# Reordering the second output projection, the turns and two powers around a Toeplitz convolution

### What is the reference?

```python
x = layernorm(x + attn0(x))                       # out = groupnorm(heads) @ Wo
kv = einsum('bhil,bhjl->bijhl', ctx, ctx)
y  = irfft(rfft(kv) * rfft(ssm_kernel))[..., :L] + kv * D
x  = layernorm(x + einsum('bijhl,bhil->bjhl', y, x))
x  = layernorm(x + experts(x))                    # 8 experts, top 2
...
```

### What was edited?

The second output projection waits for each of its normalised parts instead of for all; it stands in front of heads 13 to 15 instead of 14 and 15, and the turn of the first sequence behind it. The residual of the first sequence goes in front of the second turn, and two filler matmuls are dropped. VectorE weighs two parts instead of one before it normalises the second sequence, with the parts of the first sequence in another order. GpSimd raises both variances of the norm behind the convolution before the low part of expert 2, instead of one on each side of it. ScalarE's order of calls is as before.

```diff
--- before.py
+++ after.py
@@ -614,9 +614,8 @@
     def act_normalise(act, b):
         act.wait_ge(affine_done, 4 * b + 4)
         for j in range(NJ):
-            last = nc.scalar.activation(yT[:, b, j, :], oT_ps[b][:, j * T:(j + 1) * T], ACT.Identity,
-                                        bias=shift[:, b, j:j + 1], scale=scale[:, b, j:j + 1])
-        last.then_inc(y_done[b], 1)
+            nc.scalar.activation(yT[:, b, j, :], oT_ps[b][:, j * T:(j + 1) * T], ACT.Identity,
+                                 bias=shift[:, b, j:j + 1], scale=scale[:, b, j:j + 1]).then_inc(y_done[b], 1)
 
     def pe_average(pe, b):
         if b == 0:
@@ -631,8 +630,8 @@
             pe.wait_ge(env["X_in"], 16)
         pe.wait_ge(affine_done, 4 * b + 1)
         ln["residual"](out_ps[b][:, 0:D], b)
-        pe.wait_ge(y_done[b], 1)
         for j in range(NJ):
+            pe.wait_ge(y_done[b], j + 1)
             last = nc.tensor.matmul(out_ps[b][:, 0:D], yT[:, b, j, :], wo[:, j, :],
                                     start=False, stop=(j == NJ - 1))
         last.then_inc(multiplied, 1)
@@ -671,7 +670,7 @@
     halved = m.sem("c0_halved")
     summed = m.sem("c0_summed")
 
-    PARTS = [(b, lb, half) for b in range(B) for lb in range(LB) for half in range(2)]
+    PARTS = [(0, 0, 0), (0, 1, 0), (0, 0, 1), (0, 1, 1), (1, 0, 0), (1, 0, 1), (1, 1, 0), (1, 1, 1)]
 
     def sync_context(sp):
         sp.dma_start(C[:, :, :, :].rearrange("p m t b -> p (m t b)"), inp["c0_ctx"]).then_inc(c_in, 16)
@@ -1979,8 +1978,8 @@
             ln["pool"](pool, LN_ATTN0, 1)
             mo["pool_router"](pool)
             ln["pool"](pool, LN_CONV0, 0)
+            ln["pool"](pool, LN_CONV0, 1)
             mo["pool_low"](pool, 2)
-            ln["pool"](pool, LN_CONV0, 1)
             mo["pool_power"](pool)
             mo["pool_low"](pool, 3)
             mo["pool_exp"](pool)
@@ -2082,9 +2081,10 @@
             ln["dve_stats"](dve, LN_ATTN0, {0: (o0["multiplied"], 1)})
             ln["dve_normalise"](dve, LN_ATTN0, 0)
             ln["dve_stats"](dve, LN_ATTN0, {1: (o0["multiplied"], 2)})
-            cv["dve_weigh"](dve, 0)
+            for n in range(2):
+                cv["dve_weigh"](dve, n)
             ln["dve_normalise"](dve, LN_ATTN0, 1)
-            for n in range(1, 6):
+            for n in range(2, 6):
                 cv["dve_weigh"](dve, n)
             cv["dve_halve"](dve, 1, 0)
             for n in range(6, 8):
@@ -2151,14 +2151,13 @@
             convolve(8, 11)
             o0["pe_average"](pe, 1)
             o0["pe_multiply"](pe, 0)
-            convolve(11, 14)
+            convolve(11, 13)
             o0["pe_multiply"](pe, 1)
             ln["pe"](pe, LN_ATTN0, 0)
-            convolve(14, HC)
+            convolve(13, HC)
+            cv["pe_residual"](pe, 0)
             ln["pe"](pe, LN_ATTN0, 1)
-            keep_clock(2)
-            for b in range(B):
-                cv["pe_residual"](pe, b)
+            cv["pe_residual"](pe, 1)
             for b in range(B):
                 for lb in range(LB):
                     cv["pe_sum"](pe, b, lb)
```

### What did one profiled run look like?

The page is one execution under the profiler, slowest core; times in us unless marked ns, Lnnn a source line. Parts: engine busy times, 40 slices in busy tenths (PEclk is TensorE's granted clock), DMA queues, the critical chain, the costliest instruction groups (busy, mean ns, idle before and its releaser), DMA issues.

```text
span 209.9 us, 4179 instructions; the slowest of 8 cores (205.0 to 209.9 us)
## 1 busy us (share of the span) xinstructions
PE 193.0 (92%) x1378; PEld 170.2 (81%) x1378; DVE 155.5 (74%) x386; ACT 110.5 (53%) x367; POOL 113.8 (54%) x126
## 2 busy tenths in 40 slices
PE   7589999989989699999998999999999998989991
PEld 7445666666969699999997999999999997877890
DVE  0454799975459539767858699998999978679854
ACT  2044779886632074336432596777688765146020
POOL 3087476776470629828824368766867882126202
PEclk9985999999999999999999999999999999999998
DMA  5973996000659970582920525988989100000001
GB/s 127 265 186 103 249 283 230 1 0 3 186 187 164 358 291 0 131 301 38 323 114 0 178 75 156 293 207 300 269 230 311 46 2 5 0 0 3 0 0 50
DMA packets 18423, 29.74 MB, mean 142 GB/s; under 512 B 2753, under 2 KB 7394, under 8 KB 18402
## 3 DMA queue, kind: packets, MB, share of 16 engines
q1 hardware_dynamic: 18402, 29.47, 47.5%
HBM read 29.18 MB, written 0.29 MB: 140 GB/s over the span
## 4 chain that ended last, share of the span: by engine, by line
PE 62%; DVE 14%; DMA 10%; POOL 5%; issue 3%; SPq 2%; ACT 1%; POOLq 0%; DVEq 0%
PE scores L92 17%; DMA a_wv_raw<-in_a_wv 6%; PE scores L493 5%; PE bank L1010 5%; DMA p_w<-in_a_w 4%; PE bank L350 4%; PE bank L1407 3%; PE scores L81 3%; PE scores L1909 2%; DVE c_weighted L736 2%; PE scores L1378 2%; PE scores L485 2%; POOL ln_rstd L188 2%; PE scores L715 2%; PE scores L636 2%
## 5 line engine op out<-in xcount | busy, mean ns | idle before, releaser
L425 ACT ACTIVATE a_probs<-scores,a_negmax 128x128 f32<-128x128 f32 x64 | 22.5, 378 | 8.0 <-DVE a_negmax L432 8.0
L1169 POOL TENSOR_TENSOR a_w_lo<-a_w_full,a_w_hi 128x512 fp32r<-128x512 f32 x16 | 21.2, 1324 | 5.1 <-ACT a_w_hi L1159 5.1
L188 POOL TENSOR_TENSOR ln_rstd<-ln_var_eps,minus_half 128x1 f32<-128x1 f32 x12 | 7.0, 585 | 30.8 <-DVE ln_var_eps L136 30.8
L853 POOL TENSOR_TENSOR m_w_lo<-m_w_raw,m_w_hi 128x1024 fp32r<-128x1024 f32 x8 | 19.0, 2379 | 7.6 <-ACT m_w_hi L845 7.1
L415 POOL TENSOR_TENSOR a_scaled<-a_probs,a_factor 128x1024 f32<-128x1024 f32 x8 | 17.4, 2181 | 9.4 <-DVE a_factor L462 9.4
L1241 POOL TENSOR_TENSOR a_normed<-a_probs,a_recip 128x256 f32<-128x256 f32 x16 | 11.4, 710 | 18.0 <-DVE a_recip L1302 18.0
L1262 ACT ACTIVATE a_probs<-scores,a_negmax 128x128 f32<-128x128 f32 x32 | 11.5, 364 | 14.7 <-DVE a_negmax L1291 14.7
L1144 DVE TENSOR_TENSOR a_w_full<-a_w_raw 128x512 f32<-128x512 f32 x16 | 16.6, 1040 | 0.1
L1909 PE MATMUL scores<-ones 128*128 128x128 f32 x104 | 15.1, 295 | 1.1 <-DVE ones L2059 1.1
L1909 PEld LDWEIGHTS scores<-ones 128*128 128x128 f32 x104 | 14.1, 210 | 1.5 <-DVE ones L2059 1.1
L350 PE MATMUL bank<-p_xT,p_w 128*128 128x128 f32 x80 | 12.2, 303 | 3.2 <-DMA p_w<-in_a_w 3.2
(11 more groups left out here) (267 smaller groups left out, 617.8 us busy)
## 6 DMA issues: line engine op xcount, KB each, us to landing
a_w_raw<-in_a_w SPq DMA_DIRECT2D x16, 512.0 KB, 5.7
m_w_raw<-in_m_w SPq DMA_DIRECT2D x8, 512.0 KB, 6.2
a_wv_raw<-in_a_wv SPq DMA_DIRECT2D x8, 512.0 KB, 6.4
a_o_raw<-in_a_wo SPq DMA_DIRECT2D x16, 256.0 KB, 4.2
c_toep<-c_rows_dram SPq DMA_DIRECT2D x1, 2048.0 KB, 11.7
m_w_down<-in_m_down SPq DMA_DIRECT2D x8, 256.0 KB, 4.8
p_w<-in_a_w SPq DMA_DIRECT2D x5, 256.0 KB, 6.6
n_wo<-in_a_wo SPq DMA_DIRECT2D x1, 512.0 KB, 4.9
```

Of the source, the lines that this page charges most:

```text
L425: nc.scalar.activation(probs[:, k % 3, r, :], s_all[k % 2][:, r * T:(r + 1) * T], ACT.Exp, bias=negmax[:, k % 2, r:r + 1], accum_out=sums[ ...
L853: nc.gpsimd.tensor_tensor(w_lo[:, e % RING, :, :], w_raw[:, e % RAW, :, :], w_hi[:, e % RING, :, :].bitcast(F32), ALU.subtract).then_inc(w ...
L1169: nc.gpsimd.tensor_tensor(w_lo[:, h % RING, :, :], w_full[:, h % 2, :, :], w_hi[:, h % RING, :, :].bitcast(F32), ALU.subtract).then_inc(wl ...
```

### What were the times without the change?

| | us |
|---|---|
| median of 3 runs, slowest core | 210.76 (210.23 to 211.52) |
| the profiled execution, its own time | 211.72 |
| span of its slowest core (core 3) | 209.9 |
| spans of the other cores | 205.0 to 209.4 |
| busy on that core: TensorE matmul | 193.0 (92%) |
| VectorE | 155.5 (74%) |
| ScalarE | 110.5 (53%) |
| GpSimd | 113.8 (54%) |

### What happened to the run time?

The kernel now needs 0.57% less time.

The kernel takes 209.38 us after the change (median of 19 runs, 208.55 to 210.97) and 210.87 us before it (19 runs), 1.49 us less. The ratio of the two is 0.9943 with a 95% interval of 0.9923 to 0.9964, which is 1.2 us less, with an interval of 0.8 to 1.6 us. Ratios here compare fast runs alone, since some executions, of the kernel before too, are slower (one took 227.56 us, with a granted clock of 0.86 on its slowest core), and so they are not the quotients of the medians. The forecast was 209.5 us.

A forecast was written before the change was run, and what follows sets the result against it. The prediction took one chain through several engines, from second output projection to first expert matmul, as the bound, with GpSimd's queue the largest term; -1.35 + 0.1 = -1.25 us, kept by the expert stage, gave 209.5 us, range 208.4 to 210.8.

The forecast's parts named there:

- The main cause: GpSimd, norm behind the convolution: second square root power starts near 70.5 instead of 71.86, ahead of the 2.35 us subtraction; 1.35 us removed.
- The front part: Second projection, turns, weighing and sums, in front of GpSimd's second power: together put at +0.1 us.
- Its first link: Second output projection starts one head earlier: 0.43 + 0.22 = 0.65 us.
- ScalarE's copy of the first turned sequence: Behind the store of heads 12 and 13: copy moves from 60.17 to about 60.8, first weighing with it, by 0.65 us.
- the later second turn: TensorE, in front of the sums: its delay is paid for by losing two filler matmuls and the first residual there.
- TensorE pace the sums: Sums in front of the second normalisation: TensorE sets their pace, 32 instructions in 3.74 us, back to back.
- Two smaller statements: GpSimd's subtraction ends about 0.55 us later without holding the matmuls; TensorE idles about 1 us longer before the second turn.
- the forecast's slow side: Without fillers, granted clock may halve before the second turn; 48 summing instructions (5.6 us) double: 215.0 us; slower by over 1% 0.07.
- its large term: GpSimd's second square root power put ahead of the low-part subtraction: -1.35 us.
- its small one: Everything from the earlier second projection to the sums, in front of GpSimd's second power: +0.1 us.

### Why the kernel became faster, and which terms of the forecast missed

Starts below are counted from an anchor that the change leaves in place: the start of VectorE's first statistics of sequence 0, in the norm between the attention and the convolution. The stage runs from there to the first expert matmul, 18.13 us before and 16.59 us after the change.

**The main cause, forecast and shown.** Behind the convolution two sequences are normalised, each with a square root power on GpSimd. Between the two powers GpSimd's program had a low-part subtraction of 2.35 us for an expert that is needed much later. In the trace of before, the second variance was ready at 70.43 us and its power started at 71.86, 1.43 us later, as the subtraction ran from 69.56. The forecast took 1.35 us from the chain for putting the second power ahead of the subtraction. With that move alone the first expert matmul came 1.35 us earlier (16.78 us behind the anchor instead of 18.13), and the kernel took 0.9942 of the time (interval 0.9903 to 0.998). With the whole change but that move it came only 0.11 us earlier, and the time was that of before (1.0007, interval 0.9969 to 1.0045). This term was right in mechanism and size.

The Trainium skill ("TensorE: Matmul & The Clock Gate", section "Architectural detail: the array is 16× 32×32, not 1× 128×128") says that ScalarE and VectorE take their queues strictly in order, and that each of GpSimd's cores does so with its own. The trace agrees for GpSimd, as the power of one column (0.55 us) waited behind 2.35 us of work although its input was there. The Trainium skill's "GPSIMD Engine Reference", section "3.1 Elementwise — side-by-side cycle accounting", has 4497 ns for a two-input operation on 2048 fp32 columns; half of it, 2.25 us, is an estimate for the 1024 columns here, and the profiles before and after show 2.35 to 2.41 us, but for one of 2.66.

**The front part, forecast at +0.1 us, was worth -0.19 us.** That is the projection a head earlier, the turns, and the weighing in another order, read on top of the powers' move (16.78 to 16.59 us). Its first link was right: the projection, and the statistics behind it, came 0.66 us earlier (forecast 0.65). The terms behind it were mis-sized (the finer wait of the projection and the new order of the weighed parts were not put back by themselves, so no price of their own is shown for them):

- The forecast moved ScalarE's copy of the first turned sequence, and the first weighing on VectorE with it, by 0.65 us, since ScalarE now stores heads 12 and 13 ahead of the copy and head 13 comes behind the turn. The mechanism is there: the store begins 4.34 us behind the anchor, just where the copy began before. But it delays the copy by 0.49 and the weighing by 0.42 us, because the copy starts before the store has wholly ended (57.85 + 0.60 against 58.34). With the copy put ahead of the store the weighing came 1.08 us earlier and the first expert matmul at 15.90 us, a further 0.69 us.
- So VectorE, which no longer waits 0.45 us for the second power, ends its weighing and halving 0.12 us earlier, where the forecast had about 0.2 us later. The later start costs 0.42, the dropped wait gives 0.45, and two weighings in a row take 1.29 us instead of twice 0.69.
- On TensorE the forecast let the later second turn use up what the two dropped fillers and the moved residual give. The turn came 0.49 us later and 0.88 us were given, so the sums start 0.38 us earlier. With fillers and residual put back between turn and sums, the first expert matmul comes at 17.28 us, 0.50 us later than with the powers' move alone (16.78): without this part the front of the change would have lengthened the stage.
- The forecast had TensorE pace the sums. Before, that was so by less than 0.1 us; after the change VectorE's last halving does. The statistics of sequence 0 on VectorE follow that halving at once, and those of sequence 1 come 1.39 to 1.40 us later in the kernel after, in the one with only GpSimd's old order put back, and in the one with the copy ahead of the store, but 1.47 us later before the change and 1.79 us with fillers and residual put back. The last sums are then waiting for VectorE, and 0.19 of the 0.38 us that they started earlier is lost again. The trace shows the wait: after the change the 41st and 42nd of the 48 sums start 0.23 and 0.18 us behind the one ahead of them instead of 0.11, and the 41st is the first that needs the last halving, which ended 0.15 us before. Before the change, where that halving ended 0.29 us ahead of the 41st sum, there is no such gap.

**Two smaller statements missed as well, without cost.** The subtraction was to end 0.55 us later; against the anchor it ends 1.3 us later, because GpSimd now idles until the second variance is there. In the two profiled cores the chain from the first expert matmul to VectorE's last expert sum took 36.96 us before and after, so nothing on it waited for the subtraction. And TensorE was to idle about 1 us longer in front of the second turn, since the two fillers are gone, the ground of the forecast's slow side (the clock falling to half, 215 us). That misread the program: the fillers stood behind the second turn, not in front of it. TensorE idles 1.07 us there instead of 1.01, as the turn comes 0.49 us later, but the first residual and one more head now lie in front of it. The stretches of the kernel after in which it idles and sums (stretch, length, busy time and count per engine, granted clock, DMA share, GB/s):

```profile
core 1: us, PE busy (x) PEld busy (x) DVE busy (x) ACT busy (x) POOL busy (x), PEclk, DMA share, GB/s
...
59.00:61.00 2.00, 0.93 (x7) 0.53 (x6) 2.00 (x4) 0.60 (x1) 1.17 (x1) 1.00 1.00 247
61.00:63.00 2.00, 2.00 (x18) 1.87 (x17) 1.98 (x4) 1.44 (x3) 0.00 (x0) 1.00 0.97 106
```

The clock stayed at its upper level (2.4 GHz, granted 1.00) in both, although TensorE was busy for only 0.93 of the 2 us from 59 to 61.

**The total.** -1.35 - 0.19 = -1.54 us in the stage, on every core; -1.49 us in the median of the time, and by the ratio of the runs -1.2 us (interval -0.8 to -1.6). The whole time thus can't tell the forecast of -1.25 us from the stage's -1.54; the stage can. The forecast was near because its large term was exact and its small one was wrong by only 0.3 us, and with the wrong sign.

### What carries over to other kernels?

Look, in front of every short operation on the critical chain, at what stands ahead of it in its own engine's program: a power of 0.55 us behind an unrelated operation of 2.35 us cost 1.35 us, while the whole rest of the change gave 0.19: the earlier projection and turn and the new order of weighing alone would have cost 0.50, and two dropped fillers and a moved residual gave 0.69. When work is reordered on one engine, walk the same order through the engines that serve it: here ScalarE's list was left as it was, and one store in front of one copy kept back another 0.69 us of the stage. And anchor two traces at an event in front of the change: starts relative to it agreed within 0.02 us on eight cores, where the whole time of single runs spreads by over 1%.

### What did the runs show of the hardware that was not expected?

The distances inside the stage hardly vary: the first expert matmul stood at 16.58 to 16.60 us behind the anchor on all eight cores, while the anchor itself lay between 51.53 and 53.51 us and the spans between 204.2 and 207.6 us. The scatter of this kernel's time arises outside this stage. Part of it lies in the expert stage: from the first expert matmul to the end of VectorE's last expert sum seven cores before took 37.55 to 37.64 us and one took 39.05, and all eight after took 37.54 to 37.70. Also, ScalarE began its copy 0.49 us after the start of a store that the profile shows as 0.60 us long: here two neighbouring operations of this engine overlap by about 0.1 us in the records, and so cost less in a row than the sum of their durations.
